# Nystrom attention with landmarks multiplied into the weights and its softmaxes between the inversion products; 31 edge additions moved

## What was changed

Landmark keys and queries are multiplied into the query and key weights, so that the two softmaxes with landmarks take their scores straight from the rows, and the full queries and keys are not computed. The inversion works on 64x64 blocks, one for each head. The softmaxes, the values and the gate values lie in the gaps between the inversion's products, two jobs in a gap. Weights for the stage are loaded during the feed-forward, and the landmark sums are taken there. The edge's key is transposed, so that the adjacency, loaded whole into SBUF, is multiplied with the keys on TensorE, and a row's sum is taken against its query. In `stage_c` the first addition of a window goes from GpSimd to VectorE, and a second edge addition is sent in each window, 31 in all, which `stage_d` no longer sends. The gate is spread over the engines in another way.

```diff
-        sst(v, el, eh, 1024.0, el, ALU.mult, ALU.add).then_inc(*self.key_dve.up())
+        sst(v, el, el, 1024.0, eh, ALU.mult, ALU.add).then_inc(*self.key_dve.up())
...
+                    if n == 3:
+                        yield "acc0", w
+                    if n > 2:
                         yield "acc", w, n - 1
...
-                    if n == 5:
+                    if n in (1, 5):
                         yield "send", 1
...
+            elif kind == "acc0":
+                w, = a
+                v.wait_ge(st_act, 8 * w + 2)
+                if w > 1:
+                    v.wait_ge(sum_pe, w - 1)
+                tt(v, AC[w % 2][:, :, :], PB[8 * w % NP][:, :, :], PB[(8 * w + 1) % NP][:, :, :],
+                   ALU.add).then_inc(*acc_dve.up())
...
-                if kt == 1:
-                    if w > 1:
-                        g.wait_ge(sum_pe, w - 1)
-                    src = PB[(t - 1) % NP]
-                else:
-                    src = AC[w % 2]
-                g.step(tt(g, AC[w % 2][:, :, :], src[:, :, :], PB[t % NP][:, :, :], ALU.add), acc_pool)
+                g.wait_ge(acc_dve, w + 1)
+                g.step(tt(g, AC[w % 2][:, :, :], AC[w % 2][:, :, :], PB[t % NP][:, :, :], ALU.add), acc_pool)
...
+        for q in range(4):
+            v.wait_ge(xt_act, 4 * q + 4)
+            ins = v.e.tensor_reduce(K.ahead.XL[:, :, 32 * q:32 * q + 32],
+                                    XT[:, :, 512 * q:512 * q + 512].rearrange("p c (m l) -> p c m l", l=16), AX, ALU.add)
+        ins.then_inc(*xl_dve.up())
...
+    def load(self, sp, A, landed):
+        for name, W in (("L1_attn_qkv_w", self.WA[:, :, :]), ("L1_attn_wv_w", self.WVW[:, :, :]),
+                        ("L1_attn_out_w", self.WOUT[:, :, :]), ("L1_attn_wq", self.WQK[:, :, 0:64]),
+                        ("L1_attn_wk", self.WQK[:, :, 64:128])):
+            dma(sp, W, A[name].rearrange("(c p) n -> p c n", p=128)).then_inc(*landed.up())
...
-    def product(bk, l, r, done):
+    def background():
+
+        yield "s3", 0
+        yield "v", 4
+        yield "s1", 0
+        yield "v", 5
+        yield "v", 6
+        yield "p1", 0
+        yield "v", 7
         for p in range(4):
-            ins = mm(pe, bank(bk)[:, 128 * p:128 * p + 128], M[l][:, p, :], M[r][:, p, :])
-        ins.then_inc(*done.up())
+            yield "t3", p, 0
+            yield "t3", p, 1
+            if p < 3:
+                yield "s3", p + 1
+            yield "t1", 2 * p
+            yield "s1", 2 * p + 1
+            yield "w3", p
+            yield "b", 2 * p
+            yield "p1", 2 * p + 1
+            yield "b", 2 * p + 1
+            if p < 3:
+                yield "s1", 2 * p + 2
+            yield "t1", 2 * p + 1
+            if p < 3:
+                yield "p1", 2 * p + 2
...
+        yield "l", 0
+        yield "l", 1
+        yield "a2",
+        yield "v", 0
+        for w in range(2):
+            for k in range(2):
+                yield "m", w, k
+        yield "soft2",
+        yield "col",
+        yield "at",
+        yield "v", 1
+        yield "rm",
+        yield "v", 2
+        yield "bc",
+        yield "v", 3
...
+        while back:
+            gap = []
+            while back and (len([j for j in gap if j[0] != "p1"]) < 2 or back[0][0] == "p1"):
+                gap.append(back.pop(0))
+            gaps.append(gap)
+        for it in range(6):
+            yield "xz", it
+            yield "xzT", it
+            for step in ("p15", "p13", "z"):
+                for job in gaps.pop(0) if gaps else ():
+                    yield job
+                if step != "z" or it < 5:
+                    yield step, it
+            yield "zT", it
+            for job in gaps.pop(0) if gaps else ():
+                yield job
+        for gap in gaps:
+            for job in gap:
+                yield job
+        yield "w2",
+        for half in range(2):
+            for p in range(4):
+                yield "o", half, p
+        for i in range(11):
+            if i < 8:
+                yield "e", i
+            if 1 <= i < 9:
+                yield "et", i - 1
+            if 2 <= i < 10:
+                yield "qk", i - 2
+            if i > 2:
+                yield "x2", i - 3
+        for i in range(8):
+            yield "adj", i
...
+        def product(o, left, right, done):
             for p in range(4):
+                for h in range(2):
+                    rows = slice(64 * h, 64 * h + 64)
+                    ins = mm(pe, o[rows, p, :], left[rows, p, :], right[rows, p, :])
+            ins.then_inc(*done.up())
...
+            elif kind == "m":
+                w, k = a
+                pe.wait_ge(wt_dve if w else wt_act, 2)
+                pe.wait_ge(lb_dve, 2 - w)
+                for p in range(4):
+                    ins = mm(pe, bank(bk)[:, 128 * p:128 * p + 128], WT[w][:, p, 128 * k:128 * k + 128], LB[1 - w][:, p, :])
+                ins.then_inc(*m_pe.up())
+                free[bk] = [(m_act, nth[job])]
...
+                for half in range(2):
+                    for k in range(2):
+                        ins = mm(pe, bank(bk + half), MM[1][:, k, 128 * p:128 * p + 128],
+                                 XT[:, k, 512 * half:512 * half + 512], k == 0, k == 1)
...
+            elif kind == "s1":
+                i, = a
+                pe.wait_ge(m_act, 2)
+                for k in range(2):
+                    ins = mm(pe, bank(bk), XT[:, k, 128 * i:128 * i + 128], MM[0][:, k, :], k == 0, k == 1)
+                ins.then_inc(*r1_pe.up())
+                free[bk] = [(s1_dve, i + 1)]
...
+            elif kind == "adj":
+                i, = a
+                pe.wait_ge(q_act, 8)
+                for j in range(8):
+                    pe.wait_ge(aj_in[j], 1)
+                    ins = mm(pe, bank(bk)[:, 0:64], AJ[:, j, 128 * i:128 * i + 128], QK[:, j, 64:128], j == 0, j == 7)
+                ins.then_inc(*adj_pe.up())
+                free[bk] = [(ar_dve, i + 1)]
...
-            v.e.tensor_tensor_reduce(P3[:, i % 2, :], bank(4 + 2 * (i % 2), 2), AJ[:, i % 3, :], 1.0, 0.0, ALU.mult, ALU.add,
-                                     AR[:, i:i + 1]).then_inc(*ar_dve.up())
...
+                v.e.tensor_tensor_reduce(TS[:, i % 2, :], bank(bk)[:, 0:64], QK[:, i, 0:64], 0.125, 0.0, ALU.mult,
+                                         ALU.add, AR[:, i:i + 1]).then_inc(*ar_dve.up())
...
+        for n in range(19):
+            if n < 16:
+                sst(v, EN[:, n, :], VB[:, n, :], al[:, 0, n % 8:n % 8 + 1], EN[:, n, :], ALU.mult,
+                    ALU.subtract).then_inc(*dif_dve.up())
+            if 1 <= n < 17 and (n - 1) % 2 == 0:
+                i = n - 1
+                v.wait_ge(sq_act, i + 1)
+                v.wait_ge(dif_dve, i + 1)
+                tt(v, EN[:, i, :], EN[:, i, :], SG[:, i % 4, :], ALU.mult).then_inc(*mul_dve.up())
+            if 2 <= n < 18:
+                i = n - 2
+                mixed(v, i)
+                sst(v, X[:, i, :], EN[:, i, :], 2.0, X[:, i, :], ALU.mult, ALU.add).then_inc(*mix_dve.up())
...
-            g.step(tt(g, XLm[:, i % 4, :], XLm[:, i % 4, :], EN[:, i, :], ALU.subtract), dif_pool)
+        for i in range(1, 16, 2):
+            g.wait_ge(sq_act, i + 1)
+            g.wait_ge(dif_dve, i + 1)
+            g.step(tt(g, EN[:, i, :], EN[:, i, :], SG[:, i % 4, :], ALU.mult), mul_pool)
```

More of the change, by code:

```diff
@@ L1628, in tensor @@
                 w, = a
[L1629 removed]
+                pe.wait_ge(acc_pool, 6 * (w + 1))
                 bank_free(7)
@@ L2075, in sync, with __init__ @@
                 load("L0_ffn_next_w", NW[:, :, :], nw_in)
+            if e == 3:
+                K.ahead.load(sp, A, ahead_in)
     K.run(block, tensor, vector, scalar, gpsimd, sync)
     c.close()
+class Ahead:
+    def __init__(self, K, c):
+        sb = K.sb
+        self.WA = sb(c, "d_WA", [128, 2, 1536])
+        self.WOUT = sb(c, "d_WOUT", [128, 4, 256])
+        self.WVW = sb(c, "d_WVW", [128, 2, 256])
+        self.WQK = sb(c, "d_WQK", [128, 2, 128])
+        self.TT = sb(c, "d_TT", [128, 8, 160])
+        self.VBB = sb(c, "d_VBB", [128, 256])
+        self.OBB = sb(c, "d_OBB", [128, 256])
+        self.XL = sb(c, "d_XL", [128, 2, 128])
+        self.K = K
+    def load(self, sp, A, landed):
[3 more added lines that the diff above has]
+            dma(sp, W, A[name].rearrange("(c p) n -> p c n", p=128)).then_inc(*landed.up())
+        dma(sp, self.TT[:, :, :], A["conv_toeplitz"]).then_inc(*landed.up())
+        dma(sp, self.VBB[:, :], row(self.K, "L1_attn_wv_b")).then_inc(*landed.up())
+        dma(sp, self.OBB[:, :], row(self.K, "L1_attn_out_b")).then_inc(*landed.up())
 def stage_d(K, block, W1, tiles):
@@ L2085, in stage_d @@
     adj = K.edges.adj
+    H = K.ahead
+    WA, WOUT, WVW, WQK, TT, VBB, OBB, XL = [t[:, :, :] for t in (H.WA, H.WOUT, H.WVW, H.WQK, H.TT)] + [
+        H.VBB[:, :], H.OBB[:, :], H.XL[:, :, :]]
     c = ExitStack()
     sb = K.sb
-    QT = sb(c, "d_QT", [128, 4, 1024])
```

(195 more changed lines are left out.)

715 lines of the change are left out of this document (341 added, 374 removed).

## The program it belongs to

```python
def nystrom_attention(x, qkv_w, out_w, out_b, conv_w):        # 8 heads of 64, 64 landmarks
    q, k, v = (split(q) * scale, split(k), split(v))
    q_l = q.reshape(b, h, m, l, dh).mean(axis=3)
    k_l = k.reshape(b, h, m, l, dh).mean(axis=3)
    attn1 = softmax(einsum('bhid,bhjd->bhij', q, k_l))
    attn2 = softmax(einsum('bhid,bhjd->bhij', q_l, k_l))
    attn3 = softmax(einsum('bhid,bhjd->bhij', q_l, k))
    z = swapaxes(attn2, -1, -2) / scale2
    for _ in range(6):
        xz = attn2 @ z
        z = 0.25 * z @ (13 * I - xz @ (15 * I - xz @ (7 * I - xz)))
    out = attn1 @ (z @ (attn3 @ v)) + conv(v, conv_w)         # 33 taps along the rows
    return out.transpose(0, 2, 1, 3).reshape(b, n, h * dh) @ out_w + out_b

enc = nystrom_attention(dense, ...)[0] + dense
data = (enc @ wq) @ (enc @ wk).T / 8
A_raw = segment_sum(adj_vals * data[adj_rows, adj_cols], adj_rows, n)   # 32768 edges
alpha = softmax(A_raw)
xl = alpha[:, None] * (dense @ wv_w + wv_b)
sw = sigmoid(-xl) ** 2
xo = xl * 2 * sw + 2 * enc * (1 - sw)
```

## Baseline

| | before |
|---|---|
| time, median of 3 (lowest to highest) | 2790.32 us (2780.78 to 2792.78) |
| profiled execution, its own time | 2785.1 us |
| its span | 2783.3 us |
| granted TensorE clock, mean over the span | 0.928 |
| TensorE busy | 2434.9 us (87%) |
| VectorE busy | 1363.0 us (49%) |
| ScalarE busy | 1055.5 us (38%) |
| GpSimd busy | 1238.6 us (45%) |

### One profiled run, no edit

One profiled execution on the slowest core, in us unless ns is written; L12 is line 12 of the kernel. 1 busy time (PEld: TensorE's weight loads), 2 busy tenths in 40 slices (PEclk: granted clock), 3 DMA queues, 4 the chain that ended last, 5 costly groups with the idle time before them and its releaser, 6 DMA issues.

```text
span 2783.3 us, 32923 instructions
## 1 busy us (share of the span) xinstructions
PE 2434.9 (87%) x12236; PEld 1460.7 (52%) x12236; DVE 1363.0 (49%) x2079; ACT 1055.5 (38%) x2209; POOL 1238.6 (45%) x867
## 2 busy tenths in 40 slices
PE   7999998789889999999999957977879378889997
PEld 3333433457634444464444445864645246678886
DVE  6777676357545555435555333131243644443334
ACT  1667567333224444424444403221221346621111
POOL 2556446134338888847888924344441212100000
PEclk7999999999999999999999977998969689979999
DMA  6434332231000000010000002522111340000000
GB/s 134 111 80 91 62 72 58 67 73 1 1 1 9 13 17 13 13 1 8 14 13 13 15 23 53 136 54 42 1 16 36 108 109 1 1 23 24 23 23 30
DMA packets 136587, 110.19 MB, mean 40 GB/s; under 512 B 74759, under 2 KB 114165, under 8 KB 136429
## 3 DMA queue, kind: packets, MB, share of 16 engines
q1 hardware_dynamic: 99277, 107.16, 14.5%
q0 software_dynamic: 36864, 0.15, 3.9%
q10 hardware_dynamic: 288, 0.79, 0.2%
HBM read 83.11 MB, written 12.35 MB: 34 GB/s over the span
## 4 chain that ended last, share of the span: by engine, by line
PE 75%; DVE 11%; ACT 8%; issue 2%; DMA 1%; POOL 1%; SPq 0%; DVEq 0%; ACTq 0%; POOLq 0%
PE PS L115 73%; ACT g_SS L1323 3%; ACT a_P L837 3%; DVE g_SS L119 2%; PE PS L347 1%; DVE g_st L1252 1%; DVE SA L376 1%; DVE a_MX L731 1%; POOL c_AC L119 1%; PE PS L1171 1%; PE PS L348 1%; DVE f_TM L119 0%; DVE d_s L133 0%; DVE d_XLm L124 0%; DMA d_AJ<-adj 0%
## 5 line engine op out<-in xcount | busy, mean ns | idle before, releaser
L340 POOL DMA_INDIRECT adj<-e_EE,e_IX x256 | 403.6, 1576 | 505.0 <-DMA adj<-e_EE,e_IX 399.3
L119 POOL TENSOR_TENSOR c_AC<-c_AC,c_P 128x1024 f32<-128x1024 f32 x192 | 473.9, 2468 | 71.3 <-ACT c_P L1758 61.0
L1685 DVE TENSOR_REDUCE c_MX<-PS 128x2 f32<-128x1024 f32 x256 | 313.8, 1226 | 232.2 <-PE PS L115 230.9
L731 DVE TENSOR_REDUCE a_MX<-PS 128x2 f32<-128x1024 f32 x256 | 304.5, 1220 | 77.5 <-PE PS L115 77.0
L1758 ACT ACTIVATE c_P<-PS 128x1024 f32<-128x1024 f32 x256 | 249.9, 1023 | 220.2 <-PE PS L115 219.1
L837 ACT ACTIVATE a_P<-PS 128x512 f32<-128x512 f32 x512 | 272.1, 602 | 116.4 <-PE PS L115 115.6
L115 PE MATMUL PS<-c_P,c_VV 128*64 128x512 f32 x1024 | 247.7, 605 | 0.0
L124 POOL TENSOR_SCALAR e_EQ<-e_KR,e_KC 128x128 bf16<-128x128 f32 x256 | 162.0, 633 | 165.4 <-DMA e_KR<-adj_key 128.5
L115 PE MATMUL PS<-a_QS,a_KS 64*128 64x512 f32 x512 | 163.7, 478 | 27.2 <-ACT a_P L837 20.9
L115 PE MATMUL PS<-a_KS,a_QS 48*128 48x512 f32 x512 | 170.8, 458 | 6.8 <-DMA a_QS<-a_QH 3.6
L115 PEld LDWEIGHTS PS<-a_QS,a_KS 64*128 64x128 f32 x512 | 63.8, 186 | 186.8 <-ACT a_P L837 154.1
(11 more groups left out here) (444 smaller groups left out, 4620.9 us busy)
## 6 DMA issues: line engine op xcount, KB each, us to landing
e_KR<-adj_key SPq DMA_DIRECT2D x64, 256.0 KB, 3.5
f_W<-in_L_ffn_w SPq DMA_DIRECT2D x16, 1024.0 KB, 7.7
c_RB<-c_r SPq DMA_DIRECT2D x60, 128.0 KB, 2.9
g_FB<-in_fside_1x16xSxS SPq DMA_DIRECT2D x8, 616.0 KB, 8.1
a_QS<-a_QH SPq DMA_DIRECT2D x32, 128.0 KB, 3.9
adj<-e_zt SPq DMA_DIRECT2D x16, 256.0 KB, 4.3
adj<-e_EE,e_IX POOLq DMA_INDIRECT x256, 3.1
d_AJ<-adj SPq DMA_DIRECT2D x8, 512.0 KB, 4.9
```

The costliest lines, as they stand in the source:

```text
L119: return v.e.tensor_tensor(o, a, b, op)
L340: g.e.indirect_dma_start(self.adj, bass.IndirectOffsetOnAxis(ap=self.IXE[:, k:k + 1], axis=0), self.EE[:, k:k + 1], None, compute_op=ALU.a ...
L731: v.e.reduce_max(MX[:, u % 2, :, cc, qt, kh], bank(bk, 2).rearrange("p (e n) -> p e n", e=2), AX, negate=True).then_inc(*smax_dve.up())
L1685: v.e.reduce_max(MX[:, w % 2, :, qt, kh], bank(0, 2).rearrange("p (h n) -> p h n", h=2), AX, negate=True).then_inc(*smax_dve.up())
```

## Forecast, written ahead of the run

The prediction took the merged Nystrom stretch to be bounded by TensorE's work less what disappears. Its terms, 9 + 68 - 5 + 16 + 10 = 98 us gained, gave 2692 us, range 2652 to 2730.

## Timing with the edit

Change in run time: -4.2%.

The changed kernel takes 2671.2 us (median of 4 runs, 2665.52 to 2679.4) beside 2791.55 us before: a ratio of 0.9576, 95% interval 0.9538 to 0.9614, or about 120 us. The predicted 2692 us was 21 us too long; the range held the time.

What follows compares the result with a forecast made beforehand.

Steps and rivals of the forecast that it cites:

- The merged stretch: Nystrom stage, inversion and both landmark softmaxes: 180 us, merged and bounded by remaining TensorE work, about 109, allowed 112; 68 gained.
- the projections that go: Nystrom stage, key and query projections no longer computed: 32 products of 0.6 us, 20 us of TensorE work gone.
- the smaller inversion products: Nystrom inversion: its own products, some 50 us, lose 20 us as each 128-wide block becomes two 64-wide ones.
- Loading: Before the Nystrom stage: weights arrive, and the landmark reduction on VectorE runs, during the feed-forward; 9 us gained.
- Set-up: Nystrom stage, ahead of the inversion: transposes and landmark weights cost an estimated 5 us.
- Adjacency: Nystrom stage: adjacency times keys replaces eight score tiles and their multiplications; 28 us becomes about 12, 16 gained.
- Output and gate: End of the Nystrom stage: rewritten gate and output products, with fewer waits; 10 us gained, given without a row.
- The edges, "done in time": Nystrom stage, GpSimd: 59 edge additions take 205 us; the 28 that remain take about 98 us, done in time.
- The self-attention, predicted at zero: Self-attention before the Nystrom stage: 32 GpSimd additions go to VectorE, 31 edge additions come in; counted as nothing.
- the way to a slower end: Inversion gaps wait for whole softmax chains, gains lost, VectorE additions delay self-attention 77 us: about 2867 us; slower, chance 0.03.

## Review

### Why the prediction was right in direction and 21 us too long

The main cause of the gain is that the Nystrom stage's inversion and softmaxes became one stretch that TensorE nearly fills, with much less work in it: from 183 to 94 us, from the inversion's first scaling to the product of the inverse with the landmarks' values. In its main part TensorE was busy for 148 of 179 us and is busy for 84 of 91: its work fell by 64.5 us and its waits by 23.5. Of the 89 us, 53 were given back when three parts were undone together: the key and query projections' work put back alone cost 27.5 us, every inversion product issued twice 13.4 us, the softmaxes moved behind the inversion 11.0 us.

- **The merged stretch, predicted at 112 us (68 gained), took 91 (88 gained).** This is the term that was mis-sized. The bound was the right one, TensorE's work less what disappears, but 40 us of work were to disappear and 64.5 did. The prediction gave 20 us each to the projections that go and to the smaller inversion products; these are 30.4 us and 14.0 us. The projections were read off the wrong row: the 20 us come from the records' mean of 0.6 us in a row of 14.7 us, which is 16 products for the values, two records each; the 32 key and query products are the row of 30.4 us, 0.95 us each. The larger miss is the work that stays, which was taken at the durations it had before, though 53 busy us of it ran at a granted clock of 0.63 and 0.59; now it is 0.98. The 32 transposes of either softmax fell from 8.9 to 5.3 us and from 7.0 to 4.4 us, the small products with the values from 6.3 to 4.6, and the scores of the two softmaxes, of other shapes now, from 34.3 to 30.8.
- **What the words "softmaxes between inversion products" suggest, that hiding is the gain, is the smallest of the three parts.** With the softmaxes behind the inversion and everything else as changed, the stretch took 105 us, 11.0 more. The low clock did not come back either: 0.96 there. So what lowered it before was not that the softmaxes stand outside the inversion. Nor does the busy share tell the two apart: TensorE was busy for 46 of 58 us in these softmaxes and for 53 of 70 in the old ones. The two changed softmaxes still lie between each other's jobs, and no run put them one after the other as before, so what that is worth, in waits or in clock, stays open.
- **About 36 us of the 89 were not isolated.** Rows show parts of it: the shorter records at the higher clock (about 8 us in the three groups named, whose shapes are the same), VectorE's 18 steps between products at 415 instead of 688 ns (4.9 us), and 12 of 32 records of the values' projection moved ahead of the stretch (about 6 us). How much the clock alone gave was not tried. An estimate from rows, which includes the 8 us: TensorE was busy for 43.5 us in the old softmaxes while the granted clock was 0.50, and eight transposes of the first softmax took 1.97 us at 0.50 and 1.09 at 1.00; at that ratio the clock gave some 19 us.
- **The inversion's products, predicted at 20 us saved, fell by 14 (38.2 to 24.2 busy us).** They had been put at 50 us, what a rough subtraction left. A product of four 128-wide blocks took 1.17 us; eight 64-wide ones, the two heads of a pair on different halves of rows and columns, take 0.68. The Trainium skill, "TensorEngine Tiling (Array Packing)", Theoretical Speedup, gives up to 2x where a dimension is at most 64; this trace has 1.7x. With every product issued twice these products took 39.6 us, 15.4 more, and the stretch grew by 13.4.
- **Loading: 9 us predicted, about 8 came.** The landmark sums were not hidden; they are the last 4.6 us of the feed-forward. **Set-up: 5 us lost predicted, none came**: transposes and landmark weights fill the waits of the landmark softmax (TensorE busy 23 of 24 us, before 15). **Adjacency: 16 predicted, 10 came** (32 to 22 us): its 64 products are 14.5 us of TensorE work in 128 records of 275 ns, longer than the 12 us predicted for the whole. **Output and gate: 10 predicted, 19 came** (14 and 5). Of the 14, 11 are one group: the products of the softmax from all rows with the inverse's result, 32 records of 64x512, fell from 19.6 to 8.6 us. Before, the second head's product waited for the first's; the change drops that wait, and four records take 1.07 us instead of 2.19 at the same granted clock of 1.00. The first eight records also ran at a lower clock before. No run put this wait back.
- **The total was close in part by luck.** In the profiled executions the spans differ by 114.5 us where 98 were predicted: 20 more in the merged stretch, 9 in output and gate, 5 in set-up, less 6 in the adjacency, 1 in loading and 10.5 lost outside the stage. The rest of the 21 us lies in the spread of whole runs: the profiled execution of the kernel before was 5.2 us below the median from which the prediction started.
- **The edges, "done in time", were right, and the move was a condition, not a gain.** With the 31 additions left in the Nystrom stage the changed kernel takes 2730.4 us, 59 more: the additions that stand behind the edges on GpSimd and the adjacency's tiles, read back after the last edge, both come that much later. The self-attention's part alone (its addition on VectorE and the 31 edge additions moved) in the kernel before gave 1.0034 of its time. At 3.5 us each, 59 additions need 205 us, which the old stage had and the new one has not.
- **The self-attention, predicted at zero, was near it.** From its first to its last sum product it took 758.5 us before and 759.7 after. The addition takes 1.21 us on VectorE and took 2.37 on GpSimd, but GpSimd now waits for it (127.5 us in all). The Trainium skill, "GPSIMD Engine Reference", § 4.1 Engine selection, puts GpSimd at about twice VectorE's time for two inputs; the trace agrees with 1.95. Some 5 us more were lost between there and the first expert's output; every kernel with the changed feed-forward shows 129 to 131 us there, the two without it 121 and 126. The cause was not tried.
- What the prediction named as the way to a slower end, each gap waiting for a whole softmax chain, did not happen: TensorE waits for 7 of 91 us in the merged stretch, and VectorE is busy for 43.

### What to carry to other kernels

Before merging two serial phases, add up what each engine must still do: if that already fills the merged phase, dropping work pays nearly its full price and hiding only what is left idle (here 27.5 us for 29.3 us of work, against 11.0 us for hiding two softmaxes behind the inversion). Before a row serves as a price, find out which product it is by its operands, and how many records make one product. Work that stays may change its price too, when the clock does. And a wait between two heads' products may cost more than it seems: without one, four records here took 1.07 us instead of 2.19. When a stage is shortened, look for queues that ran beside it and had just been covered: here 31 additions on GpSimd would have taken back half of the gain, through work that stood behind them on the same engine and through the tiles that had to wait for the last of them.

### What the runs showed of the hardware

- A lower granted clock is visible in the length of the same records: the transposes of the softmax from all rows took 421 ns (median) in the kernel before, between 2060 and 2087 us, at a granted clock of 0.50, the lower of its two levels (1.2 GHz), and 273 ns in the changed kernel, at 0.98, nearly all at the upper level (2.4 GHz). TensorE was busy for 19.6 of those 27 us, with a wait for VectorE before every group of transposes. The clock had first fallen at about 2026 us, after the four us from 2021 to 2025 in which TensorE was busy for 1.35, and it stayed at 0.50 up to 2053 us, in which TensorE was busy for 23.9 of 27 us.
- Two heads' products, on different halves of the array's rows and columns, run side by side when neither waits for the other: four 64x512 records of the output took 2.19 us where the second head waited for the first (start and length in us, kernel before) and 1.07 without that wait (changed kernel), both at a granted clock of 1.00.

```profile
2107.05 2.19 PE L115 MATMUL PS<-d_EN,d_W 64*64 64x512 f32 x4
```

```profile
2003.55 1.07 PE L115 MATMUL PS<-d_EN,d_W 64*64 64x512 f32 x4
```

- A chain of indirect accumulating transfers, each waiting for the one before, ran at 3.5 us a link: 1.55 us on GpSimd and the rest until the earlier one has landed. The 59 in the old stage took 205 us; in the changed kernel with 31 put back the step was the same (60 steps from 1871.2 to 2085.0 us, 3.56 us each).
